# Routing and expert rows of a mixture-of-experts block: whole gate rows, scatters in order of slot, rows on 80 partitions

### What does this kernel compute?

```python
h = _layernorm(x) * (1 + cb) + sb
logits = h @ wg.T                                   # 64 experts
gates = jax.nn.softmax(logits, axis=-1)
w_topk, idx_topk = jax.lax.top_k(gates, TOPK)       # TOPK = 8
w_topk = w_topk / jnp.maximum(w_topk.sum(-1, keepdims=True), eps)
flat_e, flat_w, flat_t = idx_topk.reshape(A), w_topk.reshape(A), jnp.repeat(jnp.arange(T), TOPK)
order = jnp.argsort(flat_e)
se, st, sw = flat_e[order], flat_t[order], flat_w[order]
rank = jnp.arange(A) - starts[se]
valid = rank < CAPACITY                             # CAPACITY = 160
buf = jnp.zeros((NUM_EXPERTS, CAPACITY, H)).at[se, rank].set(h[st], mode='drop')
x1, x2 = jnp.split(jnp.einsum('ech,efh->ecf', buf, expert_w1), 2, axis=-1)
out = jnp.einsum('ecf,ehf->ech', x1 * jax.nn.silu(x2), expert_w2)
y = jnp.where(valid[:, None], out[se, rank] * sw[:, None], 0.0)
combined = jnp.zeros((T, H)).at[st].add(y)
x = x + gb * (shared_swiglu(h) + combined)
```

### What was edited?

A row in `slots` now has 321 words: the 256 values, all 64 gate values of the token (the reader picks the column of its own expert) and the token's number. One copy of each row serves all eight scatters of its token; the weights are no longer picked out. The slot numbers are taken so that the eight indices of a token ascend, and the scatters go through the choices first and the tiles within them. The last chunk has its own row and index buffers, and only choices 0 to 3 are scattered in the token stage; choices 4 to 7 are sent at the start of the expert stage, and the rows of expert 4 and later are loaded after they have landed (the fifth lowest slot of a token is in expert 4 or later). On TensorE the down projection of chunk 7's shared expert goes behind the gates of chunk 8. In the expert stage the 160 rows lie as two halves on 80 partitions, with one load, and four transposes of 80 rows each way. The raw weights of the shared expert are loaded in three pieces, and two buffers of the memory stage lie in the last chunk's row buffer.

```diff
 TOPK = 8
+HELD = TOPK // 2
 FFN = 768
 FC = FFN // P
 CAP = 160
 CAP_B = CAP - P
-ROW = D + 2
+HALF = CAP // 2
+ROW = D + E + 1
 NEG = -1e30
 EPS = 1e-5
 F32_EPS = 1.1920929e-07
-OFF_LIST = 20000
 HEAD_AT = [0, 2, 1, 3]
...
         "early": sb(ctx, "early", [P, HC * CH]),
+        "last_row": sb(ctx, "last_row", [P, TPC, ROW]),
+        "last_index": sb(ctx, "last_index", [P, TPC, TOPK], U32),
         "w1T": [sb(inner, f"w1T_{part}", [P, DC, HID], F32R) for part in ("high", "low")],
...
@@ -1028,11 +1032,8 @@
         fits = sb("fits", [P, TPC, E])
         slot = sb("slot", [P, TPC, E])
         slot8 = sb("slot8", [P, TPC, TOPK])
-        off = sb("off", [P, TPC, TOPK])
         index = sb("index", [P, TPC, TOPK], U32)
-        picked = sb("picked", [P, TOPK, E])
-        w8 = sb("w8", [P, TPC, TOPK])
-        row = sb("row", [P, 2, TOPK, ROW])
+        row = sb("row", [P, TPC, ROW])
 
...
+        s1_flat = [flat(t[:]) for t in s1T]
+        s1_raw, at = [], 0
+        for t in (row, buf["last_row"], hT):
+            n = min(math.prod(t.shape[1:]), DC * 2 * FFN - at)
+            s1_raw.append((slice(at, at + n), flat(t[:])[:, 0:n]))
+            at += n
         s2_raw = hidden[:, 0:FC // 2, :].rearrange("p j n -> p (j n)")
 
         base = g2
...
         BANK_Z = range(8)
         BANK_SH = [2, 3, 4, 5, 6, 7, 0, 1, 2, 3, 4, 5]
+        BANK_END = [2, 3, 4, 5, 0, 1, 6, 7, 2, 3, 4, 5]
+        LIST = 16 * TPC * TOPK
...
@@ -1133,32 +1139,36 @@
             pool.wait_ge(S("set"), 1)
             pool.affine_select(out=before[:], in_=before[:], compare_op=ALU.is_gt, fill=0.0, base=0,
                                pattern=[[1, P]], channel_multiplier=-1)
-            pool.iota(slot_base[:], pattern=[[CAP, E]], base=1, channel_multiplier=0,
+            pool.iota(slot_base[:], pattern=[[-CAP, E]], base=E * CAP, channel_multiplier=0,
                       allow_small_or_imprecise_dtypes=True)
             pool.iota(token[:], pattern=[[P, TPC]], base=0, channel_multiplier=1).then_inc(S("route_const"), 1)
 
-            def scatter(c):
-
-                pool.wait_ge(S("index"), c)
-                for t in range(TPC):
-                    wait_apart(pool, S("row_part"), (c - 1) * TPC + t + 1, S("passed_pool"))
-                    pool.tensor_copy(row[:, t % 2, :, D + 1:D + 2].bitcast(I32),
-                                     token[:, t:t + 1].unsqueeze(1).to_broadcast([P, TOPK, 1])).then_inc(S("row"), 1)
-                    wait_apart(pool, S("row"), (c - 1) * TPC + t + 1, S("passed_pool"))
-                    for k in range(TOPK):
-                        pool.indirect_dma_start(
-                            out=T["slots"], out_offset=bass.IndirectOffsetOnAxis(ap=index[:, t, k:k + 1], axis=0),
-                            in_=row[:, t % 2, k, :], in_offset=None,
-                            bounds_check=last_slot, oob_is_err=False).then_inc(S(f"row_out{t % 2}"), 16)
+            def tokens(c, row):
+
+                if not isinstance(c, int) or c > 1:
+                    wait_apart(pool, S("row_out"), (c - 1) * LIST, S("passed_pool"))
+                pool.tensor_copy(row[:, :, D + E:ROW].bitcast(I32), token[:].unsqueeze(2)).then_inc(S("row_id"), 1)
+                wait_apart(pool, S("row_id"), c, S("passed_pool"))
                 pool.tensor_scalar(token[:], token[:], float(CH), None, ALU.add).then_inc(S("token"), 1)
-                pool.wait_ge(S("token"), c)
+                wait_apart(pool, S("token"), c, S("passed_pool"))
+
+            def scatter(c, row, index, ks):
+
+                wait_apart(pool, S("weight"), c, S("passed_pool"))
+                wait_apart(pool, S("row_x"), c, S("passed_pool"))
+                wait_apart(pool, S("index"), c, S("passed_pool"))
+                scatter_rows(pool, T, row, index, ks, last_slot, S("row_out"))
 
             last_slot = pool.to_reg(E * CAP - 1)
-            scatter(1)
-            with pool.Fori(2, CHUNKS + 1) as c:
-                scatter(c)
-            pool.wait_ge(S("row_out0"), CHUNKS * TPC // 2 * TOPK * 16)
-            pool.wait_ge(S("row_out1"), CHUNKS * TPC // 2 * TOPK * 16)
+            pool.wait_ge(S("s1_low"), len(s1_raw))
+            tokens(1, row)
+            scatter(1, row, index, range(TOPK))
+            with pool.Fori(2, CHUNKS) as c:
+                tokens(c, row)
+                scatter(c, row, index, range(TOPK))
+            tokens(CHUNKS, buf["last_row"])
+            scatter(CHUNKS, buf["last_row"], buf["last_index"], range(HELD))
+            pool.wait_ge(S("row_out"), (CHUNKS - 1) * LIST + 16 * TPC * HELD)
 
...
@@ -1173,15 +1183,12 @@
                 act.wait_ge(S("lg"), c)
                 act.activation(gate[:], lg[:], ACT.Exp).then_inc(S("gate_exp"), 1)
 
-            def late_row(c, t, hm):
-
-                act.wait_ge(S("w8"), (c - 1) * TPC + t + 1)
-
-                wait_past(act, S(f"row_out{t % 2}"), ((c - 1) * 2 + t // 2) * TOPK * 16)
-                act.copy(row[:, t % 2, :, 0:D], hm[:, t, :].unsqueeze(1).to_broadcast([P, TOPK, D]))
-                act.copy(row[:, t % 2, :, D:D + 1], w8[:, t, :].unsqueeze(2)).then_inc(S("row_part"), 1)
-
-            def late_shared(c, hm):
+            def copy_rows(c, hm, row):
+
+                wait_past(act, S("row_out"), (c - 1) * LIST)
+                act.copy(row[:, :, 0:D], hm[:]).then_inc(S("row_x"), 1)
+
+            def late_shared(c, banks):
 
                 def high(j):
                     act.wait_ge(S("gT"), (c - 1) * FC + j + 1)
...
+                    act.wait_ge(S("s1_in"), 16 * len(s1_raw))
+                    for cols, raw in s1_raw:
+                        act.copy(s1_flat[0][:, cols], raw).then_inc(S("s1_high"), 1)
                 if more:
                     x_high(c + 1)
+                if after:
+                    copy_rows(c, hm, row)
                 for g, (dst, banks) in enumerate(((g1, (5, 6)), (g2, (7, 0)))):
                     for m in range(DC):
                         act.wait_ge(S("lin_mm"), c * 4 + 2 * g + m + 1)
...
@@ -1248,7 +1254,8 @@
                 body(c, True, True)
             body(CHUNKS - 1, True, False)
             late(CHUNKS)
-            late_shared(CHUNKS, hm_last)
+            act.copy(buf["last_row"][:, :, 0:D], hm_last[:]).then_inc(S("row_x"), 1)
+            late_shared(CHUNKS, BANK_END)
 
         @block.vector
         def _(dve):
...
@@ -1300,9 +1307,11 @@
                 dve.wait_ge(S("chosen"), c)
                 dve.reciprocal(wrec[:], wsum[:]).then_inc(S("wrec"), 1)
                 dve.wait_ge(S("wrec"), c)
-                dve.tensor_tensor(gate[:], gate[:], wide(wrec[:], E), ALU.mult).then_inc(S("weight"), 1)
-
-            def slots_of(c):
+                if row is not buf["last_row"]:
+                    wait_past(dve, S("row_out"), (c - 1) * LIST)
+                dve.tensor_tensor(row[:, :, D:D + E], gate[:], wide(wrec[:], E), ALU.mult).then_inc(S("weight"), 1)
+
+            def slots_of(c, index):
 
                 dve.wait_ge(S("rank_mm"), c)
                 for t in range(TPC):
...
@@ -1323,26 +1332,9 @@
                     ins = dve.max(slot8[:, t, :], slot[:, t, :])
                 ins.then_inc(S("slot8"), 1)
                 dve.wait_ge(S("slot8"), c)
-                dve.tensor_scalar(off[:], slot8[:], 1.0, float(OFF_LIST), ALU.is_lt, ALU.mult).then_inc(S("off"), 1)
-                dve.wait_ge(S("off"), c)
-
-                wait_past(dve, S("row_out0"), (c - 1) * 2 * TOPK * 16)
-                wait_past(dve, S("row_out1"), (c - 1) * 2 * TOPK * 16)
-                dve.scalar_tensor_tensor(out=index[:], in0=slot8[:], scalar=-1.0, in1=off[:], op0=ALU.add,
-                                         op1=ALU.add).then_inc(S("index"), 1)
-
-            def weights_of(c, t):
-
-                if t == 0:
-                    dve.wait_ge(S("weight"), c)
-
-                    wait_past(dve, S("row_part"), (c - 1) * TPC)
-                wait_past(dve, S("w8"), (c - 1) * TPC + t)
-                for k in range(TOPK):
-                    ins = dve.scalar_tensor_tensor(out=picked[:, k, :], in0=slot[:, t, :],
-                                                   scalar=slot8[:, t, k:k + 1], in1=gate[:, t, :],
-                                                   op0=ALU.is_equal, op1=ALU.mult, accum_out=w8[:, t, k:k + 1])
-                ins.then_inc(S("w8"), 1)
+                if index is not buf["last_index"]:
+                    wait_past(dve, S("row_out"), (c - 1) * LIST)
+                dve.tensor_scalar(index[:], slot8[:], -1.0, float(E * CAP), ALU.mult, ALU.add).then_inc(S("index"), 1)
 
             def merge(c):
 
...
-                    dve.wait_ge(S("s1_high"), 1)
-                    low(flat(s1T[1][:]), s1_raw, flat(s1T[0][:])).then_inc(S("s1_low"), 1)
+                    shared(c, BANK_SH)
+                elif not after:
+                    for i, (cols, raw) in enumerate(s1_raw):
+                        dve.wait_ge(S("s1_high"), i + 1)
```

(175 more changed lines are left out.)

8 lines of the change are left out of this document (2 added, 6 removed).

### What did one profiled run look like?

How to read it: one execution, slowest core, us unless ns; L and a number is a source line. 1 busy time by engine, 2 the same in 40 slices (tenths; PEclk the granted TensorE clock), 3 DMA queues, 4 the chain that set the end, 5 groups by cost and what they waited for, 6 DMA issues and landing times. The chain is left out here.

```text
span 2133.8 us, 36575 instructions
## 1 busy us (share of the span) xinstructions
PE 1957.9 (92%) x12372; PEld 1717.8 (81%) x12372; DVE 1209.3 (57%) x2773; ACT 862.9 (40%) x1681; POOL 973.2 (46%) x695
## 2 busy tenths in 40 slices
PE   4899999999999996999999996579999999999996
PEld 2788888888888885677777775469999999999996
DVE  6788888888888886677778777311111111111111
ACT  3556555555655653544655554211111111111111
POOL 3665665666566561055555675622222222222222
PEclk7899999999999998999999997789999999999998
DMA  5101000000100103121011110157777777777774
GB/s 205 32 31 43 30 30 30 27 32 29 40 30 29 42 10 122 45 69 34 8 40 40 40 30 11 40 184 237 239 246 251 235 234 240 249 248 231 233 246 125
DMA packets 105152, 230.31 MB, mean 108 GB/s; under 512 B 21684, under 2 KB 85771, under 8 KB 96400
## 3 DMA queue, kind: packets, MB, share of 16 engines
q1 hardware_dynamic: 80528, 217.42, 29.3%
q0 software_dynamic: 24576, 12.29, 3.8%
HBM read 194.08 MB, written 67.62 MB: 123 GB/s over the span
## 5 line engine op out<-in xcount | busy, mean ns | idle before, releaser
L1707 DVE TENSOR_TENSOR c_gT<-bank,c_sil 128x480 f32<-128x480 f32 x128 | 84.2, 658 | 614.2 <-PE bank L1624 601.4
L1724 POOL DMA_INDIRECT out_rows<-c_ya,c_xa x64 | 99.4, 1553 | 525.6 <-DVE c_yb L1697 516.5
L1149 POOL DMA_INDIRECT slots<-b_row,b_index x256 | 281.3, 1099 | 98.0 <-issue 71.5
L1624 PE MATMUL bank<-c_gT,c_w 128*128 128x160 f32 x1536 | 225.7, 303 | 0.0
L1624 PE MATMUL bank<-c_xT,early 128*128 128x160 f32 x1536 | 215.6, 300 | 0.5 <-ACT c_xT L1676 0.5
L1624 PE MATMUL bank<-c_xT,c_w 128*128 128x160 f32 x1536 | 213.9, 299 | 0.0
L1624 PEld LDWEIGHTS bank<-c_xT,early 128*128 128x128 f32 x1536 | 211.9, 191 | 0.6 <-ACT c_xT L1676 0.6
L1624 PEld LDWEIGHTS bank<-c_gT,c_w 128*128 128x128 f32 x1536 | 210.3, 190 | 2.6
L1624 PEld LDWEIGHTS bank<-c_xT,c_w 128*128 128x128 f32 x1536 | 210.4, 190 | 0.0
L1683 ACT ACTIVATE c_sil<-bank 128x480 f32<-128x480 f32 x128 | 73.0, 570 | 247.8 <-PE bank L1624 247.8
L391 POOL TENSOR_TENSOR a_prob<-a_prob,a_prec 128x1024 f32<-128x1024 f32 x33 | 62.7, 1900 | 128.7 <-DVE a_prec L685 128.7
(11 more groups left out here) (317 smaller groups left out, 5327.6 us busy)
## 6 DMA issues: line engine op xcount, KB each, us to landing
early<-in_e1T SPq DMA_DIRECT2D x32, 1536.0 KB, 7.2
c_w<-in_e1T SPq DMA_DIRECT2D x32, 1536.0 KB, 6.7
c_w<-in_e2T SPq DMA_DIRECT2D x64, 768.0 KB, 8.8
slots<-a_fill SPq DMA_DIRECT2D x16, 516.0 KB, 3.7
c_xa<-slots SPq DMA_DIRECT2D x64, 129.0 KB
a_x_in<-in_x SPq DMA_DIRECT2D x32, 128.0 KB, 2.0
xT_tiles<-a_xT SPq DMA_DIRECT2D x32, 128.0 KB, 1.7
swaT_tiles<-a_swaT SPq DMA_DIRECT2D x32, 128.0 KB, 1.7
```

The costliest lines, as they stand in the source:

```text
L1149: pool.indirect_dma_start(out=T["slots"], out_offset=bass.IndirectOffsetOnAxis(ap=index[:, t, k:k + 1], axis=0), in_=row[:, t % 2, k, :], ...
L1624: return nc.tensor.matmul(out, lhsT, rhs, start=first, stop=last, skip_group_check=True)
L1707: dve.tensor_tensor(flat(gT[p][:, g * H:(g + 1) * H, :]), psum[2 + 2 * g][:, 0:H * CAP], flat(sil[:, g * H:(g + 1) * H, :]), ALU.mult).the ...
L1724: pool.indirect_dma_start(out=T["out"], out_offset=bass.IndirectOffsetOnAxis(ap=x[:, D + 1:D + 2].bitcast(U32), axis=0), in_=y[:], in_offs ...
```

### What were the times without the change?

| what | value |
|---|---|
| time, median of 3 runs | 2139.36 us (2139.22 to 2143.32) |
| the profiled execution | 2135.53 us, its span 2133.8 us |
| TensorE busy | 1957.9 us (92%) |
| VectorE, ScalarE, GpSimd busy | 1209.3, 862.9, 973.2 us |
| indices of chunks 4, 5 and 6 written at | 1103.33, 1163.26 and 1223.21 us |
| TensorE busy in 1080 to 1160 us | 78.54 of 80 us |
| TensorE's last matmul of the token stage | at 1365.56 us |
| TensorE's idle time before the gates and the ranks of chunk 8 | 4.11 and 5.60 us |
| GpSimd begins the scatters of chunk 7, ends those of chunk 8 | 1297.19 us, about 1394 us |
| one scatter in a quiet stretch | 0.97 us and 0.30 us before the next |
| first transpose of the expert stage | 1401.73 us |
| TensorE busy in 1600 to 1800 us | 200.00 of 200 us |
| inputs of two experts in turn are transposed from | 1512.02 and 1523.15 us |

### What happened to the run time?

Faster: a run takes 4.1% less time than it did.

The changed kernel takes 2053.46 us (median of 4 runs, 2050.7 to 2056.43) against 2139.61 us before (median of 4 runs); the ratio is 0.9594 with a 95% interval of 0.9575 to 0.9612. It is 4.1% faster, and 6.5 us under the low end of the range. The profiled executions have spans of 2133.8 and 2053.2 us, 80.6 us apart. The medians are 86.2 us apart: the profiled execution of before was 4.1 us faster than its median, that of the changed kernel 1.5 us slower.

The account below looks back on a forecast made before the run. TensorE was taken to bound the chunk loop and expert stage, GpSimd the end of the token stage. 2139.4 - 38 (tail) - 20 (expert stage) - 3 (chunk loop) = 2078 us, range 2060 to 2104.

Parts of the forecast that it names:

- the expert stage: Four equal input transposes per expert take 0.44 instead of 0.81 us: up to 24 us over 64 experts, 20 taken.
- the order of gates and down projection: End of token stage: gates go ahead of a down projection, index of chunk 8 moves from 1343.9 to about 1330 us.
- the tail: End of token stage: chunk 7's scatters start near 1284 instead of 1297 us, expert stage at about 1364, 38 us earlier.
- the chunk loop: TensorE busy 78.5 of 80 us, so shorter work on VectorE and ScalarE is worth little: 3 us.
- What bounds the stages: TensorE bounds the chunk loop and the expert stage, GpSimd the end of the token stage.
- the moved scatters cost nothing in the expert stage: Sixteen scatters take some 21 us of GpSimd, about what passes before the first expert's result is ready.
- The strongest rival of the forecast: Rows of 1284 bytes make each scatter 1.96 us plus 0.30, 32 take 72 us; about 2181 us; slower given 0.04.

### Why the time fell further than predicted

The main cause of the outcome is in two places. First, the expert stage begins 49.8 us earlier (1351.97 instead of 1401.73 us), 9.5 of them at the index of chunk 7 already and 40.2 behind it, since GpSimd's scatters set its start, and the change starts them earlier and leaves sixteen of them for later. Second, TensorE bounds the expert stage, and each of 64 experts takes 10.53 instead of 11.13 us. The parts, measured apart: the 80-partition rows alone 30.8 us, the form of the row alone (one row of 321 words for all eight choices) 26.0 us, the split of the last scatters 21.6 us, the order of gates and down projection about 4 us.

The forecast was 2078 us, a gain of 61: 38 in the tail (the end of the token stage, from the index of chunk 7 on), 20 in the expert stage, 3 in the chunk loop. The traces have 40.2, 30.9 and 11.9 us. **The steps that failed are the sizes of two terms**, the expert stage (10.9 us too small) and the chunk loop (8.9 us too small); 2.2 us are in the tail. Against that stand 2.3 us by which the profiled pair differs at the index of chunk 1, and 5.6 us by which the medians lie further apart than this pair; neither is explained by the change.

**What bounds the stages** was named rightly: TensorE in the chunk loop and in the expert stage, GpSimd between them. With all 32 scatters of the last chunk back in the token stage the kernel took 2075.1 instead of 2053.5 us, and the next stage began 21.9 us later. The forecast that the moved scatters cost nothing in the expert stage held for the first result, which is sent 22.1 us after the first transpose with them and 22.6 us without. For the whole stage it isn't shown: it took 701.2 us with them and 698.3 without, in one profile each.

**The chunk loop was mis-sized: 3 us forecast, 11.9 us measured** from the index of chunk 1 to that of chunk 7. TensorE's busy share of a stretch in the middle of the loop (78.54 of 80 us) was taken for the whole loop, and from it came the claim that shorter work on ScalarE is worth little there. In the first step it isn't so. ScalarE's stream of the kernel before, behind the index of chunk 1 and, in the last row, at the same place behind the index of chunk 3:

```profile
950.16 1.91 ACT L1181 COPY b_row<-b_hm 128x2048 f32<-128x2048 f32 x1 [13.28 <-DMA slots<-b_row,b_index]
...
952.07 1.26 ACT L1214 ACTIVATE early<-bank,b1c 128x512 f32<-128x512 f32 x2
...
1073.12 1.91 ACT L1181 COPY b_row<-b_hm 128x2048 f32<-128x2048 f32 x1 [11.01 <-DMA slots<-b_row,b_index]
```

The row copy waits 13.28 us for a tile whose scatters haven't landed, and the activations of the next chunk stand behind it on the same engine. This wait is in every chunk, 10.8 to 11.4 us in the later ones, and there it costs TensorE only 0.6 to 1.1 us. In chunk 1 the copy starts 33.6 us after the index, in chunk 3 29.7 us. Some 2.3 us of the difference are the landing: 3.8 us from the end of the tile's last scatter to the copy, against 1.5, in the one chunk in which many rows are written (the scatters' queue moved 1.55 MB then, about 1500 rows, and 0.02 to 0.06 MB in each later chunk). The rest is that the scatters before it took longer. The windows of 940 to 960 us, before and then after the change (length, busy time and instructions of TensorE, its weight loads, VectorE, ScalarE and GpSimd, granted clock, DMA):

```profile
940.00:960.00 20.00, 15.72 (x71) 12.13 (x71) 15.09 (x35) 9.84 (x17) 15.63 (x15) 0.91 0.41 119
```

```profile
940.00:960.00 20.00, 20.00 (x106) 16.02 (x105) 17.97 (x39) 11.36 (x19) 15.73 (x15) 1.00 0.44 137
```

TensorE stood idle for 4.3 us waiting for those activations, until 957.77 us, and ran on at a lower granted clock (0.63 of full speed in 955 to 960 us, 0.84 in 960 to 970, 1.00 in 970 to 980); the next index came 66.5 us after the first instead of 59.1. That is 7.4 us of the 11.9. With the row's form alone changed the step is 59.1 us too, so it is the new form that takes the stall away; that the copy's wait is what did it is read from the trace and wasn't tried apart. The other five steps gained 0.9 us each, 4.5 us in all against the 3 of the forecast.

**The tail was right in mechanism and its start was wrong.** The forecast had the scatters of chunk 7 from 1284 us and the expert stage at 1364; they were 1274.3 and 1352.0 us. From the first of these scatters to the first transpose the forecast has 80 us, the trace 77.7. Of the 12 us, 9.5 are thus inherited: the index of chunk 7 itself came at 1273.3 instead of 1282.8 us. Inside the tail one step was off: the forecast had TensorE through at 1351 us, just ahead of the last scatter at 1353, and added 7 us to the store of TensorE's last rows. TensorE was through at 1338.0 us and the last scatter at 1345.5, and the first transpose came 6.5 us after that scatter, so GpSimd alone set the start. That the row form lets the scatters go at once is shown by the kernel with the row form alone, in which the first scatter of chunk 7 follows its index by 1.0 us instead of 14.35 and the whole kernel is 26.0 us faster. The order of gates and down projection was given as the reason for an index of chunk 8 some 14 us earlier. From the index of chunk 7 to that of chunk 8 the time fell from 61.1 to 43.9 us, but only 5.9 of these 17.2 us go when the order alone is undone; the last index then comes 6.5 us later, and since the scatters in front of it hold GpSimd for a part of that, the next stage starts 3.9 us later.

**The expert stage was mis-sized: 20 us forecast, 30.9 us measured.** The forecast took 0.81 us for the four input transposes of an expert before, and 0.44 us for four equal ones. It gave an equal transpose the 0.11 us that one with 128 moving columns takes. With 80 columns it takes 0.07 us (four in 0.28 us), and the down projection behind them is 0.07 us shorter as well: 0.60 us for an expert against the 0.31 us that was counted. The reason for the rest of the gain, that row sizes alternate, was right, and a run shows it apart: with the two 128-row transposes first and the two 32-row ones behind, nothing else changed, an expert took 10.87 instead of 11.13 us and the kernel 12.0 us less. This fits the Trainium skill, TensorEngine Tiling (Array Packing), section Key Properties, which says that a change of tiling mode, and not just of the tile, drains TensorE. Whether the 32-row transposes run in another tiling mode no run here shows.

**Not all of the expert stage's gain arrived.** 64 x 0.60 = 38.4 us were to be had, 30.9 came. Of the 7.5 us that are missing 4.6 are new waits; the rest was not followed. TensorE now waits for down-projection weights, in the whole expert stage of the changed kernel 4.6 us in five places (columns: who waited for whom, total, times, longest):

```profile
PE bank L1644 <- DMA c_w<-in_e2T: 4.6, 5, 1.8
```

and busy time in 1800 to 2000 us is 197.57 of 200 us, where it was 200.00. The chain of waits shows how one such wait comes about: rows of a result land late, the queue that loads weights has waited for them, and a load takes 10.99 us, longer than the 10.53 us of an expert:

```profile
1396.79 6.38 DMA out_rows<-c_y,c_x
...
1404.44 10.99 DMA c_w<-in_e2T
```

The kernel before with nothing changed but the 80-partition rows (its rows still 258 words) waits there too (3.8 us in six places), so it doesn't take the longer rows of 321 words. Whether another order of loads would bring the rest was not tried.

**The strongest rival of the forecast**, that 1284-byte rows make each scatter as dear as the slowest now, did not come: in a quiet stretch a scatter still takes 0.97 us with 0.30 us before the next, and the mean is 1143 ns over the 224 of chunks 1 to 7, where it was 1099 ns over all 256.

### What carries over to other kernels?

Read the first round of a loop by itself: here a wait that cost TensorE 0.6 to 1.1 us in later chunks cost it 4.3 us in the first, and an engine that takes its work in order passed it on. Where an engine's queue of transfers sets the start of the next stage, ask what releases its first transfer and which of its transfers the next stage needs at once; here sorting by destination made half of the last list safe to send later. For transposes on TensorE, try equal parts (80 and 80 rows of 160) in place of a full and a small one (128 and 32).

### What did the runs show of the hardware?

- A change between 128-row and 32-row transposes has a price of its own: with two changes fewer for each expert the four transposes took 0.55 instead of 0.81 us, about 0.13 us for each change. The output transposes, all of 128 rows, alternate between 128 and 32 columns of the tile that is transposed and still start 0.11 us apart, so this alternation costs nothing.
- The step from one f32 matmul or transpose to the next goes up in proportion to its moving columns in the three widths that occur here: 0.07 us at 80, 0.11 us at 128 and 0.14 us at 160 (48 matmuls in 6.52 us), each at a granted clock of 1.00.
- GpSimd's time for an indirect scatter did not depend on the length of the row: in a quiet stretch 0.97 us for 128 rows of 1032 bytes and 0.97 us for 128 rows of 1284 bytes. This holds in chunk 1 too, where about 1500 of the 4096 rows are really written (0.97 to 0.98 us for most scatters).
